# Gated attention with its two sums and its output projection reordered, a two-part threshold search, and a last stage joined to the experts

### What does this kernel compute?

```python
# layer 1
v = silu(x @ Wv.T + bv); gate = silu(x @ Wg.T + bg)
attn = relu(qq @ qk.T / 64 + bias) ** 2           # in groups of 64 tokens
quad_out = attn @ v
lin_kv = lk.T @ v / n;  lin_out = lq @ lin_kv     # over a whole batch
out = (gate * (quad_out + lin_out)) @ Wo.T + bo
# layer 4
scores = softmax(xt @ wg); top_scores, sel = top_k(scores.T, 1024)   # each of 8 experts
routed = xt[sel] * top_scores
h = silu(routed @ w1) * (routed @ w3)
out = zeros.at[sel].add(h @ w2)
# the end
x = x + layernorm(out)
```

### What was edited?

Five things. In the gated attention the quadratic part is added first and the linear part last, the projection takes one chunk for all four token tiles and then the next, and the bias of v's first tile is added between the two `lin` operations. The search runs on the upper 14 bits and then on the lower 16, in plain unrolled code with f32 candidates. The last expert's first output blocks are made two steps earlier. The last stage moves into the experts' block, with buffers laid over theirs, its first batch loaded tile by tile, and its last six batches normalised in pairs.

```diff
@@ vector of the gated attention @@
             dve.wait_ge(s_ready, b + 1)
-            for j in (1, 0):
-                nc.vector.tensor_scalar(lin[:, j, :], sT[:, :], gamma[:, j:j + 1], beta[:, j:j + 1],
-                                        ALU.mult, ALU.add).then_inc(lin_ready, 1)
             for t in range(TT):
+                if t < 2:
+                    j = 1 - t
+                    nc.vector.tensor_scalar(lin[:, j, :], sT[:, :], gamma[:, j:j + 1], beta[:, j:j + 1],
+                                            ALU.mult, ALU.add).then_inc(lin_ready, 1)
                 dve.wait_ge(v_done, TT * b + t + 1)
...
@@ tensor of the gated attention @@
-            pe.wait_ge(kv_ready, b + 1)
-            pe.wait_ge(lq_ready, b + 1)
             pe.wait_ge(att_ready, 2 * b + 2)
             halves = ((slice(0, QK), lq[:, :]), (slice(QK, P), rope[QK:P, 0, :]))
             for pair in ((0, 1), (2, 3)):
-                for e, (rows, q) in zip(pair, halves):
-                    nc.tensor.matmul(b_out[e][:, :], kv[rows, e * P:(e + 1) * P], q, start=True, stop=False)
                 for e in pair:
                     for t in range(TT):
-                        last = nc.tensor.matmul(b_out[e][:, t * P:(t + 1) * P], v[:, t, e * P:(e + 1) * P], att[:, t, :],
-                                                start=False, stop=t == TT - 1)
-                    last.then_inc(o_done, 1)
+                        nc.tensor.matmul(b_out[e][:, t * P:(t + 1) * P], v[:, t, e * P:(e + 1) * P], att[:, t, :],
+                                         start=t == 0, stop=False)
+                if pair[0] == 0:
+                    pe.wait_ge(kv_ready, b + 1)
+                    pe.wait_ge(lq_ready, b + 1)
+                for e, (rows, q) in zip(pair, halves):
+                    nc.tensor.matmul(b_out[e][:, :], kv[rows, e * P:(e + 1) * P], q, start=False, stop=True)\
+                        .then_inc(o_done, 1)
                 if pair[0] == 0:
                     gate(b, 3)
             if not final:
@@ -607,19 +610,14 @@
             else:
                 s.mix.open_tensor(pe)
             pe.wait_ge(g_ready, EC * b + EC)
-            pe.wait_ge(o_low, EC * b + EC - 1)
-            for t in range(TT):
-                if t % 2 == 0:
-                    for u in (t, t + 1):
-                        for e in range(EC - 1):
-                            product(nc, bank[5 + u // 2][:, (u % 2) * D:(u % 2 + 1) * D],
-                                    oT.parts(e, slice(u * P, (u + 1) * P)), wo.parts(e), e == 0 and u % 2 == 0, False)
-                    if t == 0:
-                        pe.wait_ge(o_low, EC * b + EC)
-                last = product(nc, bank[5 + t // 2][:, (t % 2) * D:(t % 2 + 1) * D],
-                               oT.parts(EC - 1, slice(t * P, (t + 1) * P)), wo.parts(EC - 1), False, t % 2 == 1)
-                if t % 2:
-                    last.then_inc(y_done, 1)
+            for e in range(EC):
+                pe.wait_ge(o_low, EC * b + e + 1)
+                for u in range(TT):
+                    last = product(nc, bank[5 + u // 2][:, (u % 2) * D:(u % 2 + 1) * D],
+                                   oT.parts(e, slice(u * P, (u + 1) * P)), wo.parts(e),
+                                   e == 0 and u % 2 == 0, e == EC - 1 and u % 2 == 1)
+                    if e == EC - 1 and u % 2:
+                        last.then_inc(y_done, 1)
...
@@ last stage @@
+    groups = [(0,), (1,), (2, 3), (4, 5), (6, 7)]
+    norms = [Norm(sb, f"_{n}", TT * len(g)) for n, g in enumerate(groups)]
+    place = {b: (n, i * TT) for n, g in enumerate(groups) for i, b in enumerate(g)}
...
+    PARTS = [(b, 0, TT) for b in range(B - 1)] + [(B - 1, 0, TT // 2), (B - 1, TT // 2, TT)]
+    def sync(sp):
+        summed(sp)
+        for t in range(TT):
+            sp.dma_start(tiles(y, 0, t, t + 1), acc_rows[:, t, :]).then_inc(first_in[t], 16)
+        for b in range(1, B):
+            sp.dma_start(batch_of(y, b).rearrange("p (t c) -> p t c", t=TT), acc_rows[:, TT * b:TT * b + TT, :])\
+                .then_inc(y_in[b - 1], 16)
+        for n, (b, t0, t1) in enumerate(PARTS):
+            sp.wait_ge(x_ready, n + 1)
+            sp.dma_start(out_rows[:, TT * b + t0:TT * b + t1, :],
+                         tiles(y, b, t0, t1).rearrange("p (t c) -> p t c", c=D)).then_inc(x_out, 16)
+        sp.wait_ge(x_out, 16 * len(PARTS))
...
+        def rows(n):
+            for b in groups[n]:
+                for t in range(TT):
+                    if b == 0:
+                        dve.wait_ge(first_in[t], 16)
+                    elif t == 0:
+                        dve.wait_ge(y_in[b - 1], 16)
+                    norms[n].tile_stats(nc, steps, tile_of(y, b, t), place[b][1] + t)
+        def whole(n):
+            norms[n].whole_stats(nc, steps, var_ready, minus=True, n=TT * len(groups[n]))
+        def add(b, t0=0, t1=TT):
+            dve.wait_ge(normed, TT * b + t1)
+            nc.vector.tensor_tensor(tiles(y, b, t0, t1), tiles(y, b, t0, t1), tiles(x, b, t0, t1), ALU.add)\
+                .then_inc(x_ready, 1)
+        dve.wait_ge(fill, len(groups))
+        for n in range(3):
+            rows(n)
+            whole(n)
+        rows(3)
+        add(0)
+        whole(3)
+        rows(4)
+        add(1)
+        whole(4)
+        for b in range(2, B - 1):
+            add(b)
+        for b, t0, t1 in PARTS[B - 1:]:
+            add(b, t0, t1)
...
@@ MoE, scalar and tensor @@
                 for q in range(NH):
+                    if last and q == HC + 2:
+                        move_o(e, 0, (0,))
...
-                move_o(e, 0)
+                move_o(e, 0, (1,) if last else (0, 1))
...
+                    if last and q == HC + 1:
+                        pe.wait_ge(hl_ready, NH * e + HC)
+                        out(e, par, 0, range(0, 2))
                 pe.wait_ge(hl_ready, NH * e + HC)
-                out(e, par, 0)
+                out(e, par, 0, range(2 if last else 0, HB))
...
@@ MoE, vector: search @@
+            bits = cols[:, :].bitcast(I32)
+            steps.did(nc.vector.tensor_scalar(top_part, bits, HALF, HALF, ALU.logical_shift_right,
+                                              ALU.logical_shift_left))
+            steps.did(nc.vector.tensor_scalar(low_part, bits, (1 << HALF) - 1, None, ALU.bitwise_and))
+            steps.settle()
             def search(i):
+                phase, end = int(i >= TOP), i in (TOP - 1, ROUNDS - 1)
+                keys, against = (top_part, key)[phase], value[:, phase, :]
                 for j in range(3):
-                    nc.vector.tensor_scalar(met[:, j, :], cols[:, :], cand[:, j:j + 1].bitcast(F32), None, ALU.is_ge, ALU.add,
+                    nc.vector.tensor_scalar(met[:, j, :], keys, against[:, j:j + 1], None, ALU.is_ge, ALU.add,
                                             accum_out=part[:, j:j + 1]).then_inc(part_ready, 1)
-                steps.did(nc.vector.tensor_tensor(low[:, :], low[:, :], inc[:, :], ALU.bitwise_or))
+                rungs = ladder[:, phase * TOP:phase * TOP + 1, 0:1] if end else ladder[:, i + 1:i + 2, :]
+                n = 1 if end else 3
+                steps.did(nc.vector.tensor_scalar(base[:, 0:n], rungs.rearrange("p r j -> p (r j)"), value[:, phase, 0:1],
+                                                  None, ALU.add))
                 dve.wait_ge(count_done, i + 1)
...
-                steps.did(nc.vector.tensor_tensor(inc[:, :], hits[:, :], unit[:, bass.ds(i, 1)], ALU.mult))
+                if end:
+                    outs = (low[:, phase:phase + 1], found[:, phase:phase + 1])
+                else:
+                    outs = (value[:, phase, :],)
+                for to in outs:
+                    steps.did(nc.vector.scalar_tensor_tensor(out=to, in0=unit[:, i, 0:n], scalar=hits[:, :],
+                                                             in1=base[:, 0:n], op0=ALU.mult, op1=ALU.add))
                 steps.settle()
-                steps.did(nc.vector.scalar_tensor_tensor(out=cand[:, :], in0=next_cand[:, bass.ds(3 * i, 3)],
-                                                         scalar=low[:, :], in1=inc[:, :].to_broadcast([P, 3]),
-                                                         op0=ALU.bitwise_or, op1=ALU.bitwise_or))
-                steps.settle()
-
-            UNROLL = 3
-            steps.loop(0, ROUNDS // UNROLL, lambda i: [search(UNROLL * i + k) for k in range(UNROLL)], 4 * UNROLL)
-            steps.did(nc.vector.tensor_tensor(low[:, :], low[:, :], inc[:, :], ALU.bitwise_or))
+            for i in range(TOP):
+                search(i)
+            steps.did(nc.vector.scalar_tensor_tensor(out=key, in0=top_part, scalar=found[:, 0:1],
+                                                     in1=low_part, op0=ALU.subtract, op1=ALU.add))
             steps.settle()
-
-            nc.vector.tensor_copy(low_wide[:, :], low[:, :].bitcast(F32).to_broadcast([P, P])).then_inc(aside_ready, 1)
```

(190 more changed lines are left out.)

### What does the profiler show before the change?

How to read it: one execution, slowest core, us unless ns; L and a number is a source line. 1 busy time by engine, 2 the same in 40 slices (tenths; PEclk the granted TensorE clock), 3 DMA queues, 4 the chain that set the end, 5 groups by cost and what they waited for, 6 DMA issues and landing times. The chain is left out here.

```text
span 1159.1 us, 23326 instructions
## 1 busy us (share of the span) xinstructions
PE 954.1 (82%) x8707; PEld 767.3 (66%) x8739; DVE 830.1 (72%) x2082; ACT 534.4 (46%) x974; POOL 480.5 (41%) x404
## 2 busy tenths in 40 slices
PE   5999999998799889999999983501899999999900
PEld 4766667676577668777787762301788888889800
DVE  5688888888988788888898755377665665645326
ACT  4344333334467455566566654700444444444314
POOL 1112222212434264656656533102266667755234
PEclk9999999999999989999999995755899999999955
DMA  7500000000000000000000002401245544553155
GB/s 278 191 1 0 0 0 0 0 1 1 1 0 0 1 2 3 2 3 0 0 0 0 1 2 66 150 0 52 79 115 115 105 100 81 118 116 47 23 130 188
DMA packets 47903, 56.99 MB, mean 49 GB/s; under 512 B 11492, under 2 KB 39653, under 8 KB 47717
## 3 DMA queue, kind: packets, MB, share of 16 engines
q1 hardware_dynamic: 33970, 37.98, 9.9%
q0 software_dynamic: 12288, 17.05, 8.7%
q10 hardware_dynamic: 1586, 1.19, 0.3%
HBM read 39.29 MB, written 21.10 MB: 52 GB/s over the span
## 5 line engine op out<-in xcount | busy, mean ns | idle before, releaser
L148 POOL TENSOR_TENSOR ln_rstd<-ln_var,ln_mhalf 128x4 f32<-128x4 f32 x64 | 69.9, 1092 | 295.6 <-DVE ln_var L142 278.8
L1735 POOL DMA_INDIRECT acc_dram<-moe_o,moe_mine x64 | 107.6, 1681 | 111.3 <-ACT moe_o L1809 94.2
L1997 DVE TENSOR_TENSOR moe_h<-bank,moe_gate 128x512 f32<-128x512 f32 x64 | 44.2, 691 | 100.5 <-PE bank L87 100.5
L1726 POOL DMA_INDIRECT moe_got<-z_dram,moe_mine x64 | 70.9, 1108 | 87.4 <-DVE moe_mine L1962 68.2
L1108 POOL TENSOR_TENSOR hh_feat<-hh_ex,hh_rtot 128x1024 f32<-128x1024 f32 x32 | 61.9, 1935 | 107.6 <-DVE hh_rtot L1328 107.6
L85 PE MATMUL bank<-moe_rh,moe_wl 128*128 128x512 f32 x256 | 102.2, 399 | 1.5 <-issue 1.5
L86 PE MATMUL bank<-moe_rl,moe_wh 128*128 128x512 f32 x256 | 100.8, 394 | 0.0
L87 PE MATMUL bank<-moe_rh,moe_wh 128*128 128x512 f32 x256 | 100.7, 393 | 0.0
L1819 ACT ACTIVATE moe_gate<-bank 128x512 f32<-128x512 f32 x64 | 38.3, 598 | 85.6 <-PE bank L87 85.6
L85 PE MATMUL bank<-moe_wh,moe_hl 128*128 128x256 f32 x256 | 72.9, 285 | 0.0
L87 PE MATMUL bank<-moe_wh,moe_hh 128*128 128x256 f32 x256 | 72.4, 283 | 0.0
(11 more groups left out here) (289 smaller groups left out, 2969.4 us busy)
## 6 DMA issues: line engine op xcount, KB each, us to landing
moe_raw<-in_w SPq DMA_DIRECT2D x24, 512.0 KB, 4.9
x<-in_x SPq DMA_DIRECT2D x8, 512.0 KB, 12.1
acc_dram<-const_zeros SPq DMA_DIRECT2D x8, 512.0 KB, 7.9
z_dram<-moe_o SPq DMA_DIRECT2D x8, 512.0 KB, 3.1
cl_y<-acc_dram SPq DMA_DIRECT2D x8, 512.0 KB, 4.6
out<-cl_y SPq DMA_DIRECT2D x8, 512.0 KB, 3.1
moe_got<-z_dram,moe_mine POOLq DMA_INDIRECT x64, 2.8
acc_dram<-moe_o,moe_mine POOLq DMA_INDIRECT x64, 3.8
```

Of the source, the lines that this page charges most:

```text
L148: pool.tensor_tensor(self.rstd[:, :], self.var[:, :], self.mhalf[:, :], ALU.pow).then_inc(rstd_ready, 1)
L1726: pool.indirect_dma_start(got[:, e % 2, j, :], None, s.z_dram, rows_of(e, j))\
L1735: pool.indirect_dma_start(s.acc_dram, rows_of(e, j), o[:, j, :], None, compute_op=ALU.add)\
L1997: nc.vector.tensor_tensor(h[:, q % 2, :], bank[4 + q % 2][:, :], gate[:, q % 2, :], ALU.mult)\
```

### How long did it take before?

| What | us |
|---|---|
| the profiled execution's own time | 1160.92 |
| its span | 1159.1 |
| TensorE busy, of the span | 954.1 |
| VectorE busy, of the span | 830.1 |
| 130 to 210 us (gated attention): TensorE, VectorE busy of 80 us | 74.42, 68.72 |
| one search round, from first count to first count | 2.44, and 2.83 where the loop of three rounds closes |
| one count or copy of 128x256 on VectorE in the search | 0.42 to 0.48 |
| last stage, VectorE, each batch: four statistics, the seven small operations, the add | 1.41, 0.9, 1.23 |
| last stage, ScalarE, each batch: four scalings | 2.08 |
| a 512 KB store of the output, issue to landing | 3.1 |

### Faster or slower?

Run time went down by 2.9%.

The changed kernel takes 1127.6 us (median of 4 runs, 1126.31 to 1128.75) where the kernel before, run beside it, takes 1161.39 us; the ratio is 0.971, 95% interval 0.969 to 0.973. The profiled execution has a span of 1124.1 us, 35.0 less than before.

| Stretch, in both traces | before, us | after, us | gained |
|---|---|---|---|
| start to the copy of the scores `moe_cols` (its start) | 747.44 | 733.03 | 14.4 |
| from there to the copy of the threshold `moe_low_wide` (the search) | 39.16 | 32.52 | 6.6 |
| from there to the issue of the last scatter (lists and experts) | 321.75 | 321.25 | 0.5 |
| from there to the first load of the last stage | 8.83 | 3.81 | 5.0 |
| from there to the end | 41.92 | 33.49 | 8.4 |

The account below looks back on a forecast made before the run. TensorE was taken to set the pace in gated attention, with VectorE close behind; the search was all on the path. Gains of 13 + 4.8 + 14 = about 32 us gave 1131 us, range 1123 to 1141.

Parts of the forecast that it names:

- The gated attention: Gated attention: 13 us gained of TensorE's named waits oT_low 8.9, kv 4.8 and v's bias 4.2, together 17.9 us.
- each of the three edits removes its own wait: Gated attention: quadratic matmuls first cover the kv wait, chunked projection starts on chunk 0, moved bias frees v's bank sooner.
- The search: Search for the threshold: all of it is on the path; net gain 4.8 us.
- the step of arithmetic that went: Search: a round loses the step that formed inc, 0.31 us, so 15 rounds give 4.7 us.
- the closings of the loop: Search: the four closings of the loop go, 4 x 0.39 = 1.6 us gained.
- the splitting of the keys: Search: three added operations of about 0.45 us and their waits cost 1.5 us.
- The end: From the last scatter to the kernel's end: change of blocks, earlier scatters and last stage together gain 14 us.
- the change of blocks: Between last scatter and first load of the last stage: of 8.8 us, the change of blocks goes, 4.3 us.
- the earlier scatters: End of the experts: earlier first output blocks let GpSimd finish its scatters about 1 us sooner.
- the stage itself: Last stage, first load to end: 41.9 us becomes about 33 with ungated loads and pairs normalised together, 9 less.
- the landing that stays: Between last scatter and first load: the scatter's landing remains, estimated at 4.5 us.
- The way to a slower kernel: Gated attention: later first chunks delay VectorE, next batch waits 5 us more; 8 x 5 = 40 us, giving 1183 us.

### Why was the prediction right, and in which steps it was not?

The main cause of the 33.8 us is the gated attention, 14.4 of the 35.0 us between the traces, and in it the output projection by chunks: with the old projection put back alone the kernel took 1144.4 us instead of 1127.6. The second is the joined last stage, 13.4 us from the last scatter to the end, and the third the search, 6.6 us.

**The gated attention: 13 us forecast, 14.4 found.** The prediction named three waits of TensorE, 17.9 us from 50 us on, and counted 13 of them because VectorE has little slack. Of the 17.9 us, 2.1 are left, so the waits did go. That 13 came so near is in part luck, as the cut from 17.9 was not worked out from anything. The step that failed is the one by which each of the three edits removes its own wait. With the linear part ahead again the wait for `kv` came back with 5.5 us, and the kernel was only 2.4 us slower (1129.95 us). With v's bias put back the wait for it grew from 2.1 to 5.2 us, and the kernel took 1125.92 us, no slower. With the old projection the wait for `oT_low` was 18.7 us, twice the 9.8 of before, though the other two waits were all but gone: together 19.2 us against 19.5. What was saved ahead of this place was lost again at it, by TensorE coming to it earlier or by VectorE getting its first input later; the runs don't separate the two. There the two engines waited for each other in turn: TensorE for three low halves, and then VectorE 2.0 us a batch for the projection, as all of the projection's 48 matmuls stood behind the third low half. By chunks the first 12 need only the first low half, and VectorE can make the others meanwhile. After the change no wait of VectorE for TensorE is left between 60 and 240 us, and TensorE is busy 197.51 of the 200 us from 50 to 250, where it was busy 186.48.

**The search: 4.8 us forecast, 6.6 found, in large part for another reason.** The prediction gave 4.7 us to the step of arithmetic that went, 1.6 to the closings of the loop, and took 1.5 off for the splitting of the keys. The old arithmetic merely written out as 15 rounds had rounds of 2.22 us and a search 5.0 us shorter. So most of the gain is that of the unrolled code: 15 x (2.44 - 2.22) = 3.3 us in the rounds, a term that the sum lacks, and about 1.7 in the closings. The step of arithmetic was mis-sized: its 0.31 us fell to 0.19 by the writing out alone, and the new arithmetic shortened a round only from 2.22 to 2.04 us, 15 x 0.18 = 2.7 us instead of 4.7. The keys take back 1.1. That the total came near is luck: a term too large stood in for one that was missing.

**The end: 14 us forecast, 13.9 found.** Its terms: the change of blocks 4.3 us forecast, 5.0 found between the last scatter and the first load (8.83 to 3.81 us), as the landing that stays, put at 4.5 us, took at most those 3.81; the earlier scatters 1 forecast, 0.5 found; the stage itself 9 forecast, 8.4 found. The mechanism named for the last, less work for VectorE and fewer gaps, holds: VectorE had 24.64 us to do instead of 27.24, and its waits for ScalarE went from 6.2 to 1.1 us. With single batches instead of pairs the stage was 3.1 us longer, of which 2.4 are work of VectorE.

**The way to a slower kernel** was that the first chunk of each pair is handed over later and VectorE's chain of multiplies and low halves falls behind, 5 us a batch. The first half of it happens: in the first batch VectorE's first multiply begins at 37.95 us, and at 36.87 with the linear part ahead again. The second half does not show: with the new projection no wait of TensorE for the low halves is listed, as it needs the last of them only for its last 12 matmuls. With the old projection the quadratic part ahead gained nothing (1144.4 us, and 1141.2 with all three reorderings undone, intervals that overlap), but a loss isn't shown either.

The whole sum is off by little: 31.8 us from the 1162.22 before give 1130.4 us, which the prediction has as 1131, and 1127.6 was measured.

### What carries over to other kernels?

When an engine has several waits in a loop, their sum says what can be had, but not which edit gets it: look for the pair of engines that wait for each other in turn, and hand work over in the unit in which it is made. Here the waits removed ahead of such a place came back at it until the place itself was loosened. In a chain of small dependent instructions, first write the loop out, and read what a step costs then, before changing the arithmetic.

### What did the runs show of the hardware that was not expected?

The search as a loop (three rounds to a turn on VectorE, one on TensorE), with waits and columns worked out from the loop's register, cost far more than its four closings of 0.39 us: written out, the same instructions took 2.22 instead of 2.44 us a round. A round of the loop, as it was (`moe_inc` and `moe_cand` began at 752.41 and 752.72):

```profile
752.11 0.16 DVE L1889 TENSOR_SCALAR_CACHE_REDUCE moe_hit<-bank 128x3 f32<-128x3 f32 x1 [0.21 <-PE bank L2083]
752.98 0.48 DVE L1885 TENSOR_SCALAR_CACHE_REDUCE moe_met<-moe_cols,moe_cand 128x256 bf16<-128x256 f32 x1
```

From the start of `moe_hit` to that of `moe_inc` it is 0.30 us in the loop and 0.21 written out, from `moe_inc` to `moe_cand` 0.31 and 0.19, from `moe_cand` to the next count 0.26 and 0.26. Before all three stands a wait on a count, by register in the loop. Only the two that became shorter end in an instruction that also took a column by register. So the rows point to the columns, at about 0.1 us each, and not to the waits; no run changed one without the other.

GpSimd's small power operation is stretched by VectorE's add. From the timeline of the changed kernel's last stage, first beside the statistics, then beside the adds:

```profile
1107.18 2.70 DVE L126 BATCH_NORM_STATS2 cl_ln_stats<-cl_y 128x6 f32<-128x256 f32 x8
1107.35 1.64 POOL L149 TENSOR_TENSOR cl_ln_rstd<-cl_ln_var,cl_ln_mhalf 128x8 f32<-128x8 f32 x1 [2.75 <-DVE cl_ln_var L143]
1109.07 0.20 POOL L155 TENSOR_TENSOR cl_ln_shift<-cl_ln_mean,cl_ln_rstd 128x8 f32<-128x8 f32 x1
...
1111.85 4.64 DVE L1644 TENSOR_TENSOR cl_y<-cl_y,x 128x1024 f32<-128x1024 f32 x4
1112.02 2.54 POOL L149 TENSOR_TENSOR cl_ln_rstd<-cl_ln_var,cl_ln_mhalf 128x8 f32<-128x8 f32 x1 [2.75 <-DVE cl_ln_var L143]
1114.64 0.77 POOL L155 TENSOR_TENSOR cl_ln_shift<-cl_ln_mean,cl_ln_rstd 128x8 f32<-128x8 f32 x1
```

The same operation takes 1.64 us beside the statistics, which read one input, and 2.54 beside the adds, which read two from SBUF, and the shift after it takes 0.77 us instead of 0.20. In the kernel before, on half the width, it took 1.01 us with VectorE idle and 1.91 beside an add. In the last group ScalarE waits for these two, and VectorE then 1.06 us for ScalarE, so at most about 1 us of the end hangs on it. The Trainium skill, "SBUF — State Buffer", section "SBUF: two separate sides", says that VectorE and GpSimd share one pair of ports under an exclusive lock, which a VectorE operation with two SBUF inputs takes against a GpSimd operation that reads SBUF, and that the other one is blocked for as long. For GpSimd the trace agrees in direction, and the 0.9 us lie within one add of 1.2 us. That VectorE is blocked in its turn does not show: the four adds beside the power operation took 4.64 us, 1.16 each, no longer than one by itself (1.21).
